# 64-column numerator and denominator matmuls for a pair of heads, and one reciprocal and one multiply per pair on 128 rows

### What does this kernel compute?

```python
xn = _layernorm(x)
q, k, v = (xn @ W + b for each of Wq, Wk, Wv)      # reshaped to (b, n, 16, 64)
q_prime = exp(einsum('bnhd,df->bnhf', q, wq_feat))
k_prime = exp(einsum('bnhd,df->bnhf', k, wk_feat))
k_sum   = k_prime.sum(axis=1)
D_inv   = 1.0 / (einsum('bnhf,bhf->bnh', q_prime, k_sum) + 1e-06)
context = einsum('bnhf,bnhd->bhfd', k_prime, v)
out     = einsum('bnhf,bhfd,bnh->bnhd', q_prime, context, D_inv)
x = x + (out @ Wproj + bproj) + (xn @ W.T + b + (xn @ V_r) @ C.T)
```

### What does the change do?

The denominators of a pair go to one PSUM bank and its numerators to another, the first head on partitions 0 to 63 and the second on 64 to 127. Each is built from 64-column matmuls: per pair 8 instead of 4, head alternating with head, and so the column group of TensorE alternating too. All 8 stand together, right behind the feature matmuls of the next pair. ln, exp and multiply then act once per pair on 128 rows in place of once per head on 64. ScalarE does ln and exp between the first and the second feature exponential of the next pair.

```diff
--- before.py
+++ after.py
@@ -139,7 +139,8 @@
         KF = banks[2:6]
         CX = banks[6:8]
         QF = banks[2:6]
-        NUM = banks[6:8]
+        NUM, DEN = banks[6], banks[7]
         cf_in = sem("cf_in")
@@ -506,18 +507,22 @@
                                   kt[s % 2][64 * hh:64 * hh + 64, p, :],
                                   start=True, stop=True).then_inc(p_qf, 1)
-            def numerator(m):
-                H, fc = m // 2, m % 2
-                h = H % 16
-                if fc == 0 and H >= 2:
-                    pe.wait_ge(v_y, H - 1)
-                pe.wait_ge(a_qp, m + 1)
-                mm = pe.matmul(NUM[H % 2][:],
-                               ctxF[:, 256 * h + 128 * fc:256 * h + 128 * (fc + 1)],
-                               kp[m % 8][:], start=(fc == 0), stop=(fc == 1))
-                if fc == 1:
+            def numerators(P):
+                p = P % 8
+                if P == 0:
+                    pe.wait_ge(v_dn, 32)
+                else:
+                    pe.wait_ge(v_y, P)
+                pe.wait_ge(a_qp, 4 * P + 4)
+                for bank, o in ((DEN, 64), (NUM, 0)):
+                    for fc in range(2):
+                        for hh in range(2):
+                            col = 512 * p + 256 * hh + 128 * fc + (64 - o if hh else o)
+                            mm = pe.matmul(bank[64 * hh:64 * hh + 64, :], ctxF[:, col:col + 64],
+                                           kp[(4 * P + 2 * hh + fc) % 8][:],
+                                           start=(fc == 0), stop=(fc == 1))
                     mm.then_inc(p_num, 1)
             def dense(s, k):
@@ -542,7 +547,7 @@
                               xn2[t % 4][:, i, :], start=(i == 0), stop=False)
                 else:
                     if oc == 0 and i == 8:
-                        pe.wait_ge(v_y, 16 * s)
+                        pe.wait_ge(v_y, 8 * s)
                     mm = pe.matmul(A[D_ % 2][:], W1[:, i - 8, 128 * oc:128 * (oc + 1)],
                                    yT[t % 2][:, i - 8, :], start=False, stop=(i == 15))
                     if i == 15:
@@ -554,12 +559,12 @@
                     if s < NT:
                         if u % 4 == 0:
                             q_features(m // 4)
+                            if m:
+                                numerators(m // 4 - 1)
                         for k in range(dense_before(s, u), dense_before(s, u + 1)):
                             dense(s, k)
-                    if m >= 4 and m - 4 < 32 * NT:
-                        if m == 4:
-                            pe.wait_ge(v_dn, 32)
-                        numerator(m - 4)
+                    if m == 32 * NT:
+                        numerators(8 * NT - 1)
                 if s == NT:
                     for k in range(128):
                         dense(s, k)
@@ -748,17 +753,16 @@
                 ve.tensor_copy(ctxF[:, 512 * p:512 * (p + 1)],
                                A[p % 2][:].bitcast(BF16)[:, 0:512]).then_inc(v_dn, 1)
-            def y_out(H):
-                t, h = H // 16, H % 16
-                sl = slice(64 * (h % 2), 64 * (h % 2) + 64)
-                ve.wait_ge(a_R, H + 1)
-                if h == 0:
+            def y_out(P):
+                t, p = P // 8, P % 8
+                ve.wait_ge(a_R, P + 1)
+                ve.wait_ge(p_num, 2 * P + 2)
+                if p == 0:
                     if t == 0:
                         ve.wait_ge(p_cx, 32 * NT)
                     if t >= 2:
                         ve.wait_ge(p_dn, dense_base(t))
-                ve.tensor_mul(yT[t % 2][sl, h // 2, :], NUM[H % 2][sl, :],
-                              rb[sl, 2 + (H // 2) % 2, :]).then_inc(v_y, 1)
+                ve.tensor_mul(yT[t % 2][:, p, :], NUM[:], rb[:, 2 + P % 2, :]).then_inc(v_y, 1)
             def dense_out(s, g, kind, oc):
                 D_ = dense_base(s) + g
@@ -789,12 +793,9 @@
                     if s < NT:
                         for g, kind, oc in groups_ending(s, u):
                             dense_out(s, g, kind, oc)
-                    P = 8 * s + u // 4
-                    if u % 4 == 0 and 2 <= P < 8 * NT + 2:
-                        y_out(2 * (P - 2) + 1)
-                    if u % 4 == 2 and 1 <= P < 8 * NT + 1:
-                        y_out(2 * (P - 1))
+                    P = 8 * s + u // 4 - 1
+                    if u % 4 == 1 and 0 <= P < 8 * NT:
+                        y_out(P)
                 if s == NT:
                     for oc in range(NC):
                         dense_out(s, oc, "o", oc)
@@ -877,33 +878,30 @@
                     if m == 0:
                         ac.wait_ge(p_cx, 32 * NT)
                 else:
-                    ac.wait_ge(p_num, (m - 8) // 2 + 1)
+                    ac.wait_ge(p_num, 2 * (m // 4 - 2) + 2)
                 ac.activation(kp[m % 8][:], QF[m % 4][:], AF.Exp).then_inc(a_qp, 1)
-            def inv_den(H):
-                o = 64 * (H % 2)
-                ac.wait_ge(p_num, H + 1)
-                if H >= 4:
-                    ac.wait_ge(a_R, H - 3)
-                ac.activation(rb[o:o + 64, (H // 2) % 2, :], NUM[H % 2][64 - o:128 - o, :],
-                              AF.Ln, bias=1e-6).then_inc(a_ln, 1)
-                ac.wait_ge(a_ln, H + 1)
-                if H >= 4:
-                    ac.wait_ge(v_y, H - 3)
-                ac.activation(rb[o:o + 64, 2 + (H // 2) % 2, :], rb[o:o + 64, (H // 2) % 2, :],
-                              AF.Exp, scale=-1.0).then_inc(a_R, 1)
-            for P in range(8 * NT + 2):
+            def inv_den(P):
+                ac.wait_ge(p_num, 2 * P + 1)
                 if P >= 2:
-                    inv_den(2 * (P - 2) + 1)
+                    ac.wait_ge(a_R, P - 1)
+                ac.activation(rb[:, P % 2, :], DEN[:], AF.Ln, bias=1e-6).then_inc(a_ln, 1)
+                ac.wait_ge(a_ln, P + 1)
+                if P >= 2:
+                    ac.wait_ge(v_y, P - 1)
+                ac.activation(rb[:, 2 + P % 2, :], rb[:, P % 2, :], AF.Exp,
+                              scale=-1.0).then_inc(a_R, 1)
+            for P in range(8 * NT + 1):
                 if P < 8 * NT:
-                    for j in range(4):
+                    q_exp(4 * P)
+                if P >= 1:
+                    inv_den(P - 1)
+                if P < 8 * NT:
+                    for j in range(1, 4):
                         q_exp(4 * P + j)
-                if 1 <= P < 8 * NT + 1:
-                    inv_den(2 * (P - 1))
         @blk.sync
         def _(sync):
```

### What did one profiled run look like?

The page is one execution under the profiler, slowest core; times in us unless marked ns, Lnnn a source line. Parts: engine busy times, 40 slices in busy tenths (PEclk is TensorE's granted clock), DMA queues, the critical chain, the costliest instruction groups (busy, mean ns, idle before and its releaser), DMA issues.

```text
span 1605.5 us, 27878 instructions; the slowest of 8 cores (1595.2 to 1605.5 us)
## 1 busy us (share of the span) xinstructions
PE 1532.8 (95%) x8304; PEld 695.9 (43%) x8304; DVE 798.0 (50%) x1389; ACT 947.2 (59%) x1721; POOL 63.7 (4%) x82
## 2 busy tenths in 40 slices
PE   4867999999999999998999999999999999999998
PEld 2433555555555555542344444444444444444333
DVE  4454766666666665254443444344434443444332
ACT  4424555555555555546766666666666666666671
POOL 2000000000000000000000000000000000000000
PEclk9888999999999999998999999999999999999999
DMA  9938544444444444225031333133313331332121
GB/s 174 261 94 185 158 145 145 146 145 145 145 145 145 145 145 145 52 55 157 14 118 54 112 112 118 54 111 112 119 53 112 112 118 54 112 112 92 53 93 66
DMA packets 71837, 186.05 MB, mean 116 GB/s; under 512 B 8432, under 2 KB 16624, under 8 KB 69904
## 3 DMA queue, kind: packets, MB, share of 16 engines
q1 hardware_dynamic: 43408, 108.09, 21.3%
q0 software_dynamic: 28288, 76.19, 17.4%
HBM read 142.95 MB, written 50.39 MB: 120 GB/s over the span
## 4 chain that ended last, share of the span: by engine, by line
PE 89%; DMA 3%; DVE 3%; ACT 2%; issue 2%; SPq 0%; ACTq 0%; DVEq 0%
PE ps L541 14%; PE ps L546 14%; PE ps L410 13%; PE ps L455 13%; PE ps L403 12%; PE ps L377 7%; PE ps L517 6%; PE ps L504 4%; PE ps L355 4%; DMA rows_scratch<-rr 2%; ACT kp L881 1%; DMA xtok<-x_rows 1%; ACT rb L891 1%; DVE stat L579 1%; DVE stat L663 1%
## 5 line engine op out<-in xcount | busy, mean ns | idle before, releaser
L819 ACT ACTIVATE kp<-ps 128x512 bf16<-128x512 f32 x512 | 271.4, 598 | 210.6 <-PE ps L355 210.5
L760 DVE TENSOR_TENSOR vaug<-ps,rb 64x512 bf16<-64x512 f32 x256 | 175.8, 687 | 274.0 <-ACT rb L896 273.3
L410 PE MATMUL ps<-W,xn 128*128 128x512 bf16 x1024 | 264.8, 384 | 16.8 <-DVE vaug L629 16.8
L891 ACT ACTIVATE rb<-ps 64x512 f32<-64x512 f32 x256 | 151.2, 591 | 216.2 <-PE ps L517 215.5
L881 ACT ACTIVATE kp<-ps 128x512 bf16<-128x512 f32 x512 | 264.4, 604 | 13.0 <-PE ps L504 9.9
L403 PE MATMUL ps<-xn,W 128*128 128x512 bf16 x1024 | 263.6, 383 | 0.4 <-DVE xn L680 0.4
L546 PE MATMUL ps<-vaug,W 128*128 128x512 bf16 x1024 | 262.4, 380 | 0.0
L377 PE MATMUL ps<-kp,vaug 128*128 128x256 bf16 x1024 | 199.6, 278 | 8.7 <-DVE ctxacc L644 8.7
L517 PE MATMUL ps<-kp,xtok 128*128 128x512 bf16 x512 | 193.5, 380 | 12.6 <-DVE vaug L760 12.6
L896 ACT ACTIVATE rb<-rb 64x512 f32<-64x512 f32 x256 | 160.9, 628 | 39.4 <-ACT rb L891 3.0
L783 DVE SCALAR_TENSOR_TENSOR ctxacc<-ps,bsum_sb,xb 128x512 f32<-128x512 f32 x128 | 96.2, 751 | 150.7 <-PE ps L546 150.7
(11 more groups left out here) (60 smaller groups left out, 994.7 us busy)
## 6 DMA issues: line engine op xcount, KB each, us to landing
xb<-xT POOLq DMA_DIRECT2D x16, 2048.0 KB, 14.6
outT<-ctxacc SPq DMA_DIRECT2D x128, 256.0 KB, 2.0
xtok<-x_rows SPq DMA_DIRECT2D x14, 2048.0 KB, 12.9
xb<-xT SPq DMA_DIRECT2D x28, 1024.0 KB, 18.5
xn_scratch<-xn POOLq DMA_DIRECT2D x32, 512.0 KB, 6.0
xn<-xn_scratch POOLq DMA_DIRECT2D x8, 1024.0 KB, 10.4
vaug<-xn_scratch POOLq DMA_DIRECT2D x8, 1024.0 KB, 9.8
rb<-rows_scratch SPq DMA_DIRECT2D x14, 512.0 KB, 6.4
```

Of the source, the lines that this page charges most:

```text
L410: mm = pe.matmul(A[g % 2][:], xnb[s % 2][:, dc, 128 * tc:128 * (tc + 1)], W2[:, dc, 512 * vh:512 * (vh + 1)], start=(dc == 0), stop=(dc == 7))
L760: ve.tensor_mul(yT[t % 2][sl, h // 2, :], NUM[H % 2][sl, :], rb[sl, 2 + (H // 2) % 2, :]).then_inc(v_y, 1)
L819: ac.activation(kp[n % 8][:], KF[n % 4][:], AF.Exp).then_inc(a_kp, 1)
L891: ac.activation(rb[o:o + 64, (H // 2) % 2, :], NUM[H % 2][64 - o:128 - o, :], AF.Ln, bias=1e-6).then_inc(a_ln, 1)
```

### How fast was the old version?

| | |
|---|---|
| median of 3 runs | 1602.6 us (1601.52 to 1606.31) |
| the profiled execution | 1607.0 us, span of the core shown 1605.5 us |
| PE busy | 1532.8 us (95%), 8304 matmuls |
| ACT busy | 947.2 us (59%) |
| DVE busy | 798.0 us (50%) |
| chain that ended last | PE 89%, DMA 3%, DVE 3%, ACT 2%, issue 2% |
| ln of the denominators (L891) | 64x512, 256 times, 591 ns each |
| exp of it (L896) | 64x512, 256 times, 628 ns each |
| multiply (L760) | 64x512, 256 times, 687 ns each |
| numerator matmuls (L517) | 128x512, 512 times, 380 ns each |
| feature matmuls (L504) | 64 rows, four per pair |

### What was expected?

The prediction took TensorE to bound steps 1 to 14 and the ring over ScalarE to bound step 0. It summed 1602.6 + 17 - 6.5 to about 1613 us, with a range of 1596 to 1650.

### Did it help?

Change in run time: +0.75%.

The kernel with the change takes 1615.7 us (median of 4 runs, 1615.1 to 1616.0) against 1602.1 us before (median of 4). The ratio is 1.0075, 95% interval 1.0054 to 1.0097: slower, by 9 to 16 us.

The account below looks back on a forecast made before the run.

Parts of the forecast that it names:

- TensorE bounds steps 1 to 14, so halving ln, exp and multiply saves nothing there: Steps 1 to 14: TensorE busy 620.00 of 620.00 us, so halved ln, exp and multiply save nothing.
- Eight 64-column matmuls of two heads run in four rounds, as long as four 128-column ones: Numerators and denominators per pair: four rounds, 0.87 us as before; no overlap, some 1700 us, held at one in ten.
- Each pair pays 0.1 us for the third change of shape and 0.05 for weight loads, +17 us: About 116 bound pairs: 0.1 us more for a third shape change, 0.05 for less hidden weight loads, +17 us.
- Step 0 and two pairs of step 15, where the next features wait for ScalarE to empty their banks, save 5 us: Eight pairs of step 0 and two of step 15: about 4.4 us per pair against 4.87, saving 5 us.
- One ln and one exp fall out of the last chain, 1.5 us: End of the kernel: one ln and exp drop out of the last chain, saving about 1.5 us.

### Why was the prediction nearly right, and which terms were off?

The main cause of the slowdown is one more change of the array's shape in every pair of heads, in a stretch where TensorE has no idle time. Per pair of heads TensorE goes from dense matmuls (128 x 128) to the feature matmuls (64 rows) and back. The change puts 64-column matmuls between the two and so adds a third change of shape. A pair went from 6.69 to 6.81 us and the 112 pairs of steps 1 to 14 from 749.35 to 762.60 us, +13.25 us. With the same bundle of numerator matmuls at the same place but 128 columns wide (other values, same amount of work), a pair took 6.69 us and these steps 748.9 us. With the 64-column matmuls moved between dense ones, which makes four changes of shape, they took 774.4 us; cut in two bundles, with five changes, 787.9 us. That is (787.9 - 748.9) / 3 / 112 = 0.116 us for each.

The Trainium skill says, in "TensorEngine Tiling (Array Packing)", section "Key Properties", that changing the tiling mode, and not just the tile, drains TensorE. The traces agree in that every change costs time, 0.11 to 0.12 us here; what happens in the array meanwhile they don't show.

Step by step:

- *TensorE bounds steps 1 to 14, so halving ln, exp and multiply saves nothing there.* Right. With ln, exp and multiply put back to two instructions on 64 rows each, and the matmuls as changed, these steps took the same 762.6 us.
- *Eight 64-column matmuls of two heads run in four rounds, as long as four 128-column ones.* Right. They take 0.99 us until the next instruction, of which 0.12 is the change of shape, and the four wide ones take 0.87. The Trainium skill's "TensorEngine Tiling (Array Packing)", section "Theoretical Speedup", has up to twofold for a dimension of at most 64. The trace agrees: eight matmuls in four rounds of 0.216 us.
- *Each pair pays 0.1 us for the third change of shape and 0.05 for weight loads, +17 us.* Right in kind, somewhat too large: 0.12 us in all, +13.25 us in steps 1 to 14, and some 0.5 us in the last four pairs of step 15. The 0.1 us was a little low. The 0.05 us for the loads (5.8 of the 17 us) rested on no row, and no run shows it: with the same loads moved elsewhere the time changed only by the changes of shape.
- *Step 0 and two pairs of step 15, where the next features wait for ScalarE to empty their banks, save 5 us.* This term was mis-sized. In the steady pairs of step 0 the sum was about right, 4.30 us where 4.4 was forecast, down from 4.87. But not all pairs are steady. Where the clock stayed full, the first four took 2.75, 3.24, 4.20 and 4.76 us before and 2.75, 4.19, 4.18 and 4.30 after: before, ScalarE came to the first ln only behind the second pair's exponentials, so that the second pair was short. (On the slowest core with the change the first pair took 4.49 us, at the lower clock.) Step 0 as a whole gained 1.9 us. The first two pairs of step 15 took 3.82 and 4.87 us before, and 4.29 and 4.29 to 5.17 after, next to no saving or none, and the whole step gained nothing.
- *One ln and one exp fall out of the last chain, 1.5 us.* Right in kind, and 3.2 us were gained. The longest wait of TensorE for the last heads fell from 2.13 to 0.28 us, 1.85 us. The clock was not in the forecast: before, the granted clock fell to a mean of 0.57 for 4 us after that wait, and sixteen dense matmuls took 5.14 us in place of 3.46, 1.7 us more; after, it stayed at 1.00. The changes of shape that the change adds behind the last features take some 0.3 us of this back.

The sum forecast +10.5 us, and the traces give -1.9 + 13.25 + 0 - 3.2, so +8.2 us, for the second stage as a whole +8.3. The two savings together were 5.1 us where 6.5 were forecast. That the total came this near is in part luck. The cost was put over 3 us too high and the savings of step 0 and step 15 some 3 us too high, while the saving at the end was put 1.7 us too low; these misses partly cancel. And the times are further apart than the traces explain, which brought the measured 1615.7 us nearer to the 1613 forecast.

The times of the whole kernel are 13.7 us apart, ratio 1.0075 with an interval from 1.0054. The traces don't explain all of that. The first stage, whose code is unchanged, ends between 727 and 738 us on the various cores, longest where the granted clock was lowest, and the kernel before itself, measured again later, took 1608.4 us in the median and not 1602.1. Such a spread is the likely rest, but it was only argued.

### What carries over to other kernels?

In a stretch where TensorE is full, count the changes of the array's shape (128 x 128, 64 rows, 64 columns) as one counts instructions: here each costs 0.11 to 0.12 us, about half of what a 128 x 128 matmul on 512 tokens takes (0.216 us), and work on ScalarE or VectorE that is saved there returns nothing. If small tiles are needed, put all matmuls of one shape together. Bundling by itself was free: with the numerators bundled but 128 columns wide, a kernel of other values that only shows the cost, the time was 0.9942 of the time before, as the savings of step 0 and of the end were left and nothing stood against them. Pairing two heads into 128 rows does halve ln, exp and multiply (597 ns for 128 rows against 591 for 64), but that pays only where ScalarE or the chain behind it sets the time.

### What did the runs show of the hardware that was not expected?

- The weight load of a 64-column tile is not shorter than that of a 128-column one: 109 ns on average against 98. No cost of it is to be seen: the 64-column matmuls run in rounds of 0.216 us like the others.
- A wait of 2.13 us of TensorE, after some 39 us without one, was followed by about 4 us at a mean granted clock of 0.57; a wait of 0.28 us in the same place was not. In the kernel before, the lower clock made up 1.7 us of the 3.2 us between the two ends. A wait of 2.21 us in the changed kernel with ln, exp and multiply on 64 rows again was followed by a lower clock on five cores, and by none on three, so such a wait does not always bring the fall.
- The new arrangement cost 0.80 us per pair in step 0. With the same ln and exp instructions as the kernel before, but the numerators in one bundle and ln and exp between the first and the second feature exponential, a pair took 5.67 us and not 4.87. ScalarE stood still for 0.67 us before the first exponential and 0.20 before the ln, where the trace before shows no such pause.
